# An attention layer over a dense adjacency matrix: the prologue in another order, and GpSimd's operations in halves

### Which function is being tuned?

```python
h = jnp.maximum(_layernorm(x), 0.0) @ W
s1, s2 = h @ a[:128, 0], h @ a[128:, 0]
e = leaky_relu(s1[:, None] + s2[None, :], 0.2)
attention = softmax(where(adj > 0, e, -9e15), axis=1)
out = x + elu(attention @ h)
```

### Which lines change?

Statistics of the next part are taken in VectorE's dependency gaps of the part before (`between`), and the variance takes one operation less. `wa_rep` is spread by ScalarE. s2 is turned straight from its bank, and ScalarE's copy to rows comes after the turn. The signs of chunk 0 come in one piece, s2 rows 2 and 3 behind the exponentials. s1 of parts 1 to 3 is turned, spread and copied between the products of pair 0, in bank `work3`; h groups have three banks where they had four. The row factors are made by ScalarE (`row_factors`) where VectorE had `constants` before it. VectorE evacuates group 9 too; the column means and the first codes stand ahead of the first scaled factors. GpSimd's normalising and its low parts are each two instructions of 256 columns.

```diff
-        s1_ps = acc_plus[1]
+        s1_ps = [acc_plus[1]] + [work[3]] * (XP - 1)
         misc_ps = acc_minus[1]
-        mean_ps = acc_minus[1][:, 0:F]
+        mean_ps = work[3][:, 0:F]
         max_ps = acc_minus[1][:, F:2 * F]
-        s1b_ps = acc_minus[1][:, 512 - NS * NB:512]
+        s1b_ps = [bank_[:, 512 - NS * NB:512] for bank_ in [acc_minus[1]] + [work[3]] * (XP - 1)]
+        HB = 3
...
-        DVE_EVACS = (11, 13, 15)
+        DVE_EVACS = (9, 11, 13, 15)
...
-        def low_part(eng, gr, w):
-            lo = uv[:, NK * gr:NK * gr + NK, UW * w + R:UW * w + R + F]
-            hi = uv[:, NK * gr:NK * gr + NK, UW * w:UW * w + F]
-            return eng.tensor_tensor(lo, uv32[gr % UVR][w], hi, ALU.subtract)
+        def low_part(eng, gr, w, k0=0, k1=NK):
+            lo = uv[:, NK * gr + k0:NK * gr + k1, UW * w + R:UW * w + R + F]
+            hi = uv[:, NK * gr + k0:NK * gr + k1, UW * w:UW * w + F]
+            return eng.tensor_tensor(lo, uv32[gr % UVR][w][:, k0:k1, :], hi, ALU.subtract)
...
-                def along(row):
-                    return ln[:, row, NQ * gr:NQ * gr + NQ].rearrange("p (g o) -> p g o", o=1)\
-                        .to_broadcast([P, NQ, F])
+                def along(row, g):
+                    return ln[:, row, NQ * gr + g:NQ * gr + g + 2].rearrange("p (g o) -> p g o", o=1)\
+                        .to_broadcast([P, 2, F])
                 pool.wait_ge(rstd_ready, gr // GP + 1)
                 if gr >= 4:
                     pool.wait_ge(turned, gr - 3)
-                pool.tensor_tensor(hn[:, gr % 4, :, :], x_sb[:, gr // GP, :, gr % GP, :], along(7), ALU.mult)\
-                    .then_inc(scaled, 1)
-                pool.wait_ge(scaled, i + 1)
-                pool.tensor_tensor(hn[:, gr % 4, :, :], hn[:, gr % 4, :, :], along(3), ALU.add)\
-                    .then_inc(hn_pool, 1)
+                for g in (0, 2):
+                    pool.tensor_tensor(hn[:, gr % 4, g:g + 2, :], x_sb[:, gr // GP, g:g + 2, gr % GP, :], along(7, g),
+                                       ALU.mult).then_inc(scaled, 1)
+                for g in (0, 2):
+                    pool.wait_ge(scaled, 2 * i + 1 + g // 2)
+                    ins = pool.tensor_tensor(hn[:, gr % 4, g:g + 2, :], hn[:, gr % 4, g:g + 2, :], along(3, g), ALU.add)
+                ins.then_inc(hn_pool, 1)
...
                 for w in range(1 if gr in LOW_DVE else 2):
                     pool.wait_ge(high_ready, 2 * gr + w + 1)
-                    low_part(pool, gr, w).then_inc(low_pool, 1)
+                    low_part(pool, gr, w, 0, NK // 2)
+                    low_part(pool, gr, w, NK // 2, NK).then_inc(low_pool, 1)
...
             def s2_rows(i):
-                act.wait_ge(s2_mm, i + 1)
+                act.wait_ge(s2_turned_parts, i + 1)
                 act.activation(s2row[:, 512 * i:512 * (i + 1)].rearrange("p (m b k) -> p m k b", k=NK, b=32),
                                s2_ps[i % 2][:, :].rearrange("p (m k b) -> p m k b", k=NK, b=32),
                                ACT.Copy).then_inc(s2_copied, 1)
...
+            def spread_wa():
+                act.wait_ge(pe_weights, 3)
+                act.activation(wa_rep[:, :, :], misc_ps[:, 128:130].rearrange("p (i o) -> p i o", o=1)
+                               .to_broadcast([P, 2, 32]), ACT.Copy).then_inc(wa_ready, 1)
             root(0)
-            for gr in range(G):
-                if gr not in POOL_GROUPS:
-                    normalise(gr)
-                if gr % GP == 1 and gr // GP + 1 < XP:
-                    root(gr // GP + 1)
-                if gr == 4:
-                    act.wait_ge(weights_step, 4)
-                    act.activation(small[:, 3:4], small[:, 2:3], ACT.Sqrt, scale=float(F)).then_inc(bound_root, 1)
-                if gr >= 2 and gr - 2 not in DVE_EVACS:
-                    evacuate(gr - 2)
-                if gr in (10, 14):
-                    s2_rows(gr // 4 - 2)
+            normalise(0)
+            normalise(1)
+            spread_wa()
+            root(1)
+            evacuate(0)
+            evacuate(1)
+            normalise(4)
+            evacuate(2)
+            normalise(5)
+            evacuate(3)
+            root(2)
+            evacuate(4)
+            normalise(8)
+            evacuate(5)
+            evacuate(6)
+            normalise(9)
+            root(3)
+            evacuate(7)
+            evacuate(8)
+            normalise(12)
+            normalise(13)
+            evacuate(10)
+            s2_rows(0)
+            evacuate(12)
+            act.wait_ge(weights_step, 3)
+            act.activation(small[:, 3:4], small[:, 2:3], ACT.Sqrt, scale=float(F)).then_inc(bound_root, 1)
             act.wait_ge(minus_one, 1)
-            act.activation(small[:, 12:13], small[:, 7:8], ACT.Exp)
-            for gr in (G - 2, G - 1):
-                if gr not in DVE_EVACS:
-                    evacuate(gr)
+            act.activation(small[:, 11:12], small[:, 7:8], ACT.Exp)
+            evacuate(14)
+            s2_rows(1)
             act.wait_ge(s1bias_ready, 1)
             act.wait_ge(s2_copied, 2)
-            signs(0, 0, (0,))
-            s2_rows(2)
-            s2_rows(3)
-            signs(0, 0, (1, 2))
+            signs(0, 0, (0, 1, 2, 3))
...
+            def row_factors():
+                act.wait_ge(s1col_ready, 1)
+                for i in range(2):
+                    act.activation(zmax[:, i, :], s1col[:, :], ACT.Relu, scale=(2 * i - 1) * (1.0 - ALPHA),
+                                   bias=small[:, 18 + i:19 + i]).then_inc(zmax_ready, 1)
+                act.wait_ge(zmax_ready, 2)
+                act.activation(a_plus[:, :], zmax[:, 0, :], ACT.Exp, scale=-1.0).then_inc(aexp_ready, 1)
+                act.activation(a_minus[:, :], zmax[:, 1, :], ACT.Exp, scale=-1.0).then_inc(aexp_ready, 1)
...
             act.activation(bscaled[:, :, :], bexp[:, :, :], ACT.Copy, scale=small[:, 8:9]).then_inc(bscaled_ready, 1)
-            signs(0, 0, (3,))
+            s2_rows(2)
             act.wait_ge(bscaled_ready, 1)
             act.activation(bexp[:, :, :], bexp[:, :, :], ACT.Copy, scale=FP16_TOP).then_inc(bexp_ready, 1)
             high_parts(0)
+            s2_rows(3)
...
             s1_columns()
             high_parts(8)
+            row_factors()
...
-            act.wait_ge(s2_step, 5)
-            act.activation(a_plus[:, :], zmax[:, 1, :], ACT.Exp).then_inc(aexp_ready, 1)
-            act.activation(a_minus[:, :], zmax[:, 2, :], ACT.Exp).then_inc(aexp_ready, 1)
             act.wait_ge(aexp_ready, 1)
             fetch_factors(0)
...
+            for i, factor in enumerate((-1.0, -ALPHA, ALPHA - 1.0, 1.0 - ALPHA)):
+                dve.memset(small[:, 12 + i:13 + i], factor).then_inc(minus_one, 1)
...
+            stats_done = [0] * XP
+            def more_stats(i, count):
+                if i == XP:
+                    return
+                for k in range(stats_done[i], min(stats_done[i] + count, NQ * GP)):
+                    g, m = (k // GP, GP * i + k % GP) if i == 0 else (k % NQ, GP * i + k // NQ)
+                    if i == 0 and k % GP == 0:
+                        dve.wait_ge(x_started[g], 16)
+                    elif i and k == 0:
+                        dve.wait_ge(x_landed[i], 16 * NQ)
+                    dve.bn_stats(stats[:, NQ * m + g, :], x_sb[:, i, g, m % GP, :]).then_inc(stats_taken, 1)
+                    stats_done[i] = k + 1
+            def between(ins, i, count):
                 step[0] += 1
                 ins.then_inc(stats_step, 1)
+                if i:
+                    more_stats(i + 1, count)
                 dve.wait_ge(stats_step, step[0])
             def variances(i):
                 part = slice(i * NB // XP, (i + 1) * NB // XP)
-                if i:
-                    dve.wait_ge(x_landed[i], 16 * NQ)
-                for g in range(NQ):
-                    if i == 0:
-                        dve.wait_ge(x_started[g], 16)
-                    for m in range(GP * i, GP * (i + 1)):
-                        ins = dve.bn_stats(stats[:, NQ * m + g, :], x_sb[:, m // GP, g, m % GP, :])
-                after(ins)
+                more_stats(i, NQ * GP)
                 mean_e, m2_e = stats[:, part, 1], stats[:, part, 2]
                 mean_o, m2_o = stats[:, part, 4], stats[:, part, 5]
+                if i:
+                    more_stats(i + 1, 1)
+                dve.wait_ge(stats_taken, NQ * GP * (i + 1))
                 dve.tensor_tensor(ln[:, 4, part], mean_e, mean_o, ALU.subtract)
-                dve.tensor_tensor(ln[:, 5, part], m2_e, m2_o, ALU.add)
-                after(dve.tensor_tensor(ln[:, 0, part], mean_e, mean_o, ALU.add))
-                dve.tensor_scalar(ln[:, 5, part], ln[:, 5, part], 1.0 / F, EPS, ALU.mult, ALU.add)
-                after(dve.scalar_tensor_tensor(ln[:, 6, part], ln[:, 4, part], 0.25, ln[:, 4, part],
-                                               ALU.mult, ALU.mult))
```

(219 more changed lines are left out.)

10 lines of the change are left out of this document (removed).

### What did one profiled run look like?

How to read it: one execution, slowest core, us unless ns; L and a number is a source line. 1 busy time by engine, 2 the same in 40 slices (tenths; PEclk the granted TensorE clock), 3 DMA queues, 4 the chain that set the end, 5 groups by cost and what they waited for, 6 DMA issues and landing times.

```text
span 990.8 us, 24322 instructions
## 1 busy us (share of the span) xinstructions
PE 955.6 (96%) x8489; PEld 837.6 (85%) x8613; DVE 876.3 (88%) x1187; ACT 640.8 (65%) x814; POOL 729.5 (74%) x1028
## 2 busy tenths in 40 slices
PE   4878999999999999999999999999999999999997
PEld 3467888888888888888888888888888888888886
DVE  7799998899888988898899888988998889889984
ACT  5867677666666776666666776666667766666670
POOL 5359987768787877777887768778877877778800
PEclk9999999999999999999999999999999999999999
DMA  7455688879987888889888779888988988898820
GB/s 250 187 193 213 232 316 321 309 264 329 344 304 254 337 313 311 302 296 330 300 318 296 298 276 347 296 316 292 342 291 295 329 304 290 306 346 298 295 106 16
DMA packets 92605, 281.43 MB, mean 284 GB/s; under 512 B 48432, under 2 KB 56752, under 8 KB 60848
## 3 DMA queue, kind: packets, MB, share of 16 engines
q0 software_dynamic: 76800, 251.84, 69.8%
q1 hardware_dynamic: 15792, 29.44, 8.0%
HBM read 276.89 MB, written 4.19 MB: 284 GB/s over the span
## 4 chain that ended last, share of the span: by engine, by line
PE 90%; DVE 5%; issue 1%; POOL 1%; ACT 1%; DMA 1%; SPq 0%; DVEq 0%
PE acc_plus L1075 45%; PE acc_minus L1076 44%; POOL uv L335 1%; DVE uv L642 1%; PE work L1032 1%; DMA uv<-in_x_dram 1%; DVE hn L887 0%; DVE edge L770 0%; DVE plus L790 0%; DVE code L780 0%; SPq L277 0%; DVE uv L335 0%; PE acc_minus L996 0%; DVE uv L709 0%; ACT uv L534 0%
## 5 line engine op out<-in xcount | busy, mean ns | idle before, releaser
L1075 PE MATMUL acc_plus<-uv,plus 128*128 128x258 f16 x4096 | 905.4, 274 | 8.6 <-POOL uv L335 7.7
L1076 PE MATMUL acc_minus<-uv,minus 128*128 128x258 f16 x4096 | 905.2, 274 | 0.0
L271 POOL DMA_DIRECT2D raw<-in_adj_dram x960 | 664.9, 715 | 173.2 <-DVE edge L770 132.1
L430 ACT ACTIVATE code<-s2row,s_now 128x1024 int8<-128x1024 f32 x480 | 508.7, 1136 | 63.7 <-DVE plus L790 62.7
L1075 PEld LDWEIGHTS acc_plus<-uv,plus 128*128 128x128 fp8e4 x4096 | 401.7, 98 | 58.8 <-POOL uv L335 9.4
L1076 PEld LDWEIGHTS acc_minus<-uv,minus 128*128 128x128 fp8e4 x4096 | 401.7, 98 | 49.0
L770 DVE TENSOR_SCALAR edge<-raw 128x4096 uint8<-128x4096 int32 x124 | 280.4, 2303 | 9.2 <-issue 9.1
L790 DVE STREAM_TRANSPOSE plus<-code 128x1024 uint32<-128x1024 uint32 x128 | 159.4, 1245 | 56.8 <-PE acc_minus L1076 51.9
L780 DVE SCALAR_TENSOR_TENSOR code<-code,edge 128x1024 uint32<-128x1024 uint32 x128 | 157.2, 1228 | 8.0
L460 ACT ACTIVATE hn<-hn 128x256 f32<-128x256 f32 x32 | 13.3, 417 | 206.5 <-DVE hn L834 206.5
L795 DVE TENSOR_SCALAR minus<-plus 128x1024 uint32<-128x1024 uint32 x128 | 89.9, 702 | 4.4
(11 more groups left out here) (117 smaller groups left out, 308.3 us busy)
## 6 DMA issues: line engine op xcount, KB each, us to landing
raw<-in_adj_dram POOLq DMA_DIRECT2D x960, 256.0 KB, 4.6
raw<-in_adj_dram SPq DMA_DIRECT2D x64, 128.0 KB
raw<-in_adj_dram SPq DMA_DIRECT2D x32, 256.0 KB
uv<-in_x_dram SPq DMA_DIRECT2D x16, 256.0 KB, 5.5
hn<-in_x_dram SPq DMA_DIRECT2D x32, 128.0 KB, 3.7
out_dram<-hn SPq DMA_DIRECT2D x32, 128.0 KB, 4.2
w_sb<-in_L_gnn_W_dram SPq DMA_DIRECT2D x1, 64.0 KB, 3.2
a_sb<-in_L_gnn_a_dram SPq DMA_DIRECT2D x2, 0.5 KB, 3.2
```

What stands on the lines that cost most here:

```text
L271: eng.dma_start(raw_rows[q][32 * g:32 * g + 32, s, :], adj_view[g, q // 2, 2 * (q % 2) + s, n, :, :, :]).then_inc(landed, 16)
L430: act.activation(code[:, slot, s * CC:(s + 1) * CC], s2row[:, h * CC:(h + 1) * CC], ACT.Sign, bias=bias).then_inc(signs_ready, 1)
L1075: pe.matmul(acc_plus[par][:, 0:2 * R], plus8[slot][:, gr % NT, k, :], uv[:, j, 0:2 * R], **ends)
L1076: ins = pe.matmul(acc_minus[par][:, 0:2 * R], minus8[slot][:, gr % NT, k, :], uv[:, j, UW:UW + 2 * R], **ends)
```

### What were the times without the change?

| | |
|---|---|
| time, median of 3 runs | 991.93 us (991.64 to 993.93) |
| profiled execution, its own time | 992.82 us |
| its span | 990.8 us |
| TensorE matmul busy | 955.6 us, 96% |
| VectorE busy | 876.3 us, 88% |
| ScalarE busy | 640.8 us, 65% |
| GpSimd busy | 729.5 us, 74% |
| chain that ended last | TensorE 90%, VectorE 5%, GpSimd, ScalarE, DMA and issue 1% each |

### What did the forecast say?

TensorE was taken to bound the long run, so only its start could move, paced by a relay up to the first scaled factors, then by VectorE. 3 + 4 - 0.5, or 6.5 us less, gave 985.4 us, range 979.0 to 991.5.

### What happened to the run time?

The edit hardly moved the run time (+0.26%).

| | before | after |
|---|---|---|
| time, median of 18 runs each | 992.51 us | 995.24 us |
| ratio of the times, 95% interval | | 1.0026 (1.0020 to 1.0033) |
| profiled execution, its own time; its span | 992.82; 990.8 us | 994.85; 993.2 us |
| VectorE busy | 876.3 us | 868.5 us |
| GpSimd busy | 729.5 us | 734.0 us |

The kernel became slower by about 2.6 us (0.26% of 992.5), although the factors begin 3 us earlier and VectorE works 7.8 us less. The second addition of pair 0 is VectorE's operation that joins the plus and minus products of its second block; here it serves as the mark at which the loop starts.

The account below looks back on a forecast made before the run.

Parts of the forecast that it names:

- An earlier start, by 3 us: Up to the first scaled factors at 48.69 us: a relay between engines sets the pace and gets 3 us shorter.
- The last inverse root: On VectorE, ending at 29.69 us: some 4 us earlier with statistics in its gaps, of which 2.5 us is passed on.
- Turning s2 from its bank: Before the first scaled factors: takes ScalarE's copy of the last s2 row off the relay, about 1.2 us.
- VectorE sets the pace from there: From the first scaled factors to the long run: VectorE loses constants, first code and column means, gains s1 work; net 4 us.
- Halves count zero: GpSimd's split instructions: shorter waits for VectorE against more instructions and products waiting for low parts; counted as zero.
- The danger named for the other side: Halved low parts interlock with VectorE: GpSimd 0.3 us behind on each of 28, products wait 8.4 us longer; 994 us.
- Two s1 products between the products and one bank less for h cost 0.5 us: On TensorE before the long run: s1 products between its own products and fewer h banks, allowed to cost 0.5 us.
- The loop keeps its time: The long run of product chunks: TensorE busy 200.00 of 200.00 us, so only its start can move.

### Why was the prediction wrong?

The forecast was 985.4 us, 6.5 us faster; measured were 995.24 us against 992.51, 2.6 us slower by the ratio. The main cause: what the loop waits for is pair 0's last product, and that follows GpSimd's low parts, not VectorE; the change gave GpSimd more to do and let it wait in the middle, so its last low part ended at 107.35 us instead of 104.72. With the low parts whole again the changed kernel took 993.14 us; with the s1 work in its old place as well, 990.58 us. By the ratios to the kernel before (1.0026, 1.0006, 0.9979) halves cost 2.0 us, the new place of the s1 work 2.7, and the rest of the change gains 2.1, each known to about 1 us either way.

- **An earlier start, by 3 us: right, by other sums.** The first scaled factors began at 45.73 instead of 48.69 us. The last inverse root was to come 4 us earlier and came 0.9 earlier (it ended at 28.83, before at 29.69). Part of the missing time shows in VectorE's operations on 16 columns, which mostly took 0.17 us before: in the third of the four parts of x three of them took 0.59 to 0.65 us, while GpSimd normalised. That the halves of the normalising did it was not tried by itself. Turning s2 from its bank gave more than the 1.2 us I put: from the end of the last s2 product (41.49 before, 40.27 after) to the maximum (44.74, 41.09) it took 3.25 us before and 0.82 after.
- **VectorE sets the pace from there, so 4 us less work on it is 4 us of time: this step failed.** Between 80 and 100 us VectorE was 94 and 100% busy and GpSimd 90 and 93%; but part of VectorE's share was waiting, as its 1.20 us on 64 columns had shown. Before the change VectorE did come last, with pair 0's first addition, but TensorE waited only 0.5 us for it; that wait was all that faster work on VectorE could remove there, and GpSimd came next. With whole low parts and VectorE's work cut, GpSimd's last 19 low parts took from 71.27 to 104.72 us, 33.5 us; before the change 32.8. Work taken from VectorE did not speed this sequence at all, and in the changed kernel VectorE then waited 5.33 us for products. Over all runs the sequence took 32.8 us in the old order, 33.5 in the new one with whole low parts, and 36.7 to 37.0 with halves, wherever it started.
- **Halves count zero: wrong by 2 us here, and by 3.2 us when put alone into the kernel before (996.18 against 992.94).** The danger named for the other side was that halves interlock with VectorE and GpSimd falls behind by 0.3 us on each of 28 low parts. That size was right: their busy time rose by 8.0 us, or 0.29 each. A start 2 us earlier and smaller gaps between them took up the larger part of that, so they ended 2.6 us later and not 8.4. The 994 us of that path came near the measured time by luck: it set 8.4 us of waiting against a gain of 6.5, where the runs show 2.0 and 2.7 against 2.1. And the interlock is not most of it, by this estimate: back to back, the next low part starts 1.12 us after a whole one and 1.26 after two halves; on 19 of them that is 2.7 of the 3.3 us between 33.5 and 36.7.
- **Two s1 products between the products and one bank less for h cost 0.5 us: wrong, 2.7 us for the place of the s1 work.** I priced the work and not its round trips. Product, turn, spread and copy of a part alternate between TensorE and VectorE in one bank, and the program puts the factors of groups 4 and 5 behind them on VectorE, so these factors came only at 60.72 and 65.80 us and GpSimd idled for 2.30 and 3.76 us. With the work in its old place (and whole low parts) these two waits were nothing and 0.32 us. How the 2.7 us divide stays open: the new place also left TensorE waiting for 3.1 us, and it ran at half clock from 50 to 58 us, so that the first round trip was slow for that reason as well (a spread of 1.73 us, later ones 0.96). The bank taken from h was not tried by itself.
- **The loop keeps its time: right.** From pair 0's second addition, where the loop starts, to the last addition of the kernel it was 873.61 us before and 872.95 after; every run with the changed order or with halves shows 872.95 or 872.96.

Of the 3.5 us by which GpSimd would finish earlier with both costs undone (101.24 against 104.72 us), the profiled execution kept 0.9 at the start of the loop. TensorE waited 4.2 us for the last low part, and its granted clock was 0.50 for the products behind it.

### What carries over to other kernels?

Ask which engine's sequence runs without a gap up to the moment when the long run starts; of two engines that are both 95% busy, the one that the other waits for sets the time. Here the last low part of GpSimd was the thing to move, and a cut on VectorE that didn't bring it forward came back as a wait. Before an instruction is split to shorten a neighbour's wait, price the split on the engine that issues it; and before a chain of small steps is put between other work, count its round trips between engines, not its busy time.

### What did the runs show of the hardware?

The halves did what a shorter lock should do for VectorE. Its two edge operations beside the last low parts took 6.41 us with whole low parts and 5.43 with halves (5.44 with halves alone in the kernel before), where two such operations take 4.49 in the loop. The Trainium skill ("SBUF — State Buffer", section "Who interferes with whom") says that a VectorE instruction that uses the port pair shared with GpSimd and a GpSimd instruction exclude each other for a whole instruction. The traces agree: with whole low parts the one that began at 71.27 us beside an edge operation of 2.28 us took 3.07 us, where one undisturbed took 1.16. GpSimd's own wait didn't shrink with the split: beside the last edge operations a whole low part took 3.2 us and a half 2.72, about 2.1 more than the 1.12 and 0.63 us from start to start without them. So the split took waiting from VectorE, which had time, and charged GpSimd, which had none, for more instructions.

TensorE's granted clock was 0.50 after a wait of 4.2 us (whole low parts) and 0.57 on average from 50 to 60 us in the kernel after, behind a wait of 3.12 us. It isn't so behind every wait: with halves alone in the kernel before, TensorE waited 2.99 us up to 104.40 us, and the clock stayed at 1.00. Where it does fall and the products behind the wait are themselves on the path, the wait is paid twice.
